# A multi-layer transformer block on one core: a first phase for eight tiles, with the loads and statistics of the other tiles inside the attention steps

**Profiler page.** One profiled execution on the slowest core, in us unless ns is written; L12 is line 12 of the kernel. 1 busy time (PEld: TensorE's weight loads), 2 busy tenths in 40 slices (PEclk: granted clock), 3 DMA queues, 4 the chain that ended last, 5 costly groups with the idle time before them and its releaser, 6 DMA issues. The chain is left out here.

```text
span 1765.9 us, 45940 instructions
## 1 busy us (share of the span) xinstructions
PE 1382.7 (78%) x11754; PEld 964.4 (55%) x11755; DVE 1394.5 (79%) x4523; ACT 782.7 (44%) x1901; POOL 1114.2 (63%) x1227
## 2 busy tenths in 40 slices
PE   3998888888871949999991687878778888577777
PEld 1655555555541547888880354555455555355555
DVE  5689888888865549888885688788788886799996
ACT  1555555455540214555550334444444444455553
POOL 2027777777776753444436777777777772577775
PEclk9999999899995969999995768777877778799998
DMA  5432222222211936777762222222222220000000
GB/s 180 115 131 69 64 67 68 64 67 65 68 53 45 234 101 188 216 218 217 217 195 69 64 65 64 64 62 64 65 62 64 65 62 14 0 18 18 18 16 26
DMA packets 218820, 155.53 MB, mean 88 GB/s; under 512 B 93954, under 2 KB 201860, under 8 KB 217860
## 3 DMA queue, kind: packets, MB, share of 16 engines
q0 software_dynamic: 31744, 65.08, 12.6%
q1 hardware_dynamic: 113268, 44.61, 9.4%
q10 hardware_dynamic: 73744, 45.09, 8.8%
HBM read 87.55 MB, written 67.11 MB: 88 GB/s over the span
## 5 line engine op out<-in xcount | busy, mean ns | idle before, releaser
L404 POOL DMA_INDIRECT rows<-rows_out,slot x384 | 370.5, 965 | 131.7 <-issue 125.0
L387 POOL DMA_INDIRECT rows_in<-to_send,slot x324 | 315.1, 973 | 96.4 <-issue 90.9
L484 PEld LDWEIGHTS pt_ps<-const_sb,probs 128*128 128x128 f32 x1024 | 118.2, 151 | 231.8 <-issue 224.8
L484 PE MATMUL pt_ps<-const_sb,probs 128*128 128x128 f32 x1024 | 179.8, 302 | 68.2 <-ACT probs_t L619 67.2
L1312 POOL DMA_DIRECT2D xin<-rows_in x224 | 122.8, 548 | 161.1 <-issue 150.4
L696 DVE SCALAR_TENSOR_TENSOR x_all<-rows,weights,x_all 128x128 f32 (+1 forms) x384 | 132.9, 346 | 74.9 <-DMA rows<-rows_out,slot 70.2
L649 ACT ACTIVATE probs<-score_ps 128x512 f32<-128x512 f32 x256 | 142.3, 595 | 111.5 <-PE score_ps L461 106.9
L913 DVE TENSOR_REDUCE neg_max<-score_ps 128x8 bf16<-128x512 f32 x256 | 169.2, 683 | 25.0 <-PE score_ps L451 23.4
L451 PE MATMUL score_ps<-k_sb,q_sb 64*64 64x512 f32 x1024 | 177.8, 773 | 0.0
L525 PE MATMUL b_ps<-v_sb,probs_t 128*64 128x18 f32 x4096 | 172.6, 219 | 6.0 <-ACT probs_t L639 0.2
L525 PEld LDWEIGHTS b_ps<-v_sb,probs_t 128*64 128x64 f32 x4096 | 148.1, 145 | 39.4 <-issue 23.9
(11 more groups left out here) (239 smaller groups left out, 3218.9 us busy)
## 6 DMA issues: line engine op xcount, KB each, us to landing
rows_out<-yout ACTq DMA_DIRECT2D x112, 256.0 KB, 2.7
cx<-in_ctx SPq DMA_DIRECT2D x256, 64.0 KB
xin<-rows_in SPq DMA_DIRECT2D x224, 64.0 KB, 2.0
xin<-rows_in POOLq DMA_DIRECT2D x224, 64.0 KB, 2.8
rows<-rows_out,slot POOLq DMA_INDIRECT x384
rows_in<-to_send,slot POOLq DMA_INDIRECT x324, 2.2
x_all<-in_x SPq DMA_DIRECT2D x4, 1024.0 KB, 9.8
rows_in<-zeros ACTq DMA_DIRECT2D x4, 1024.0 KB, 5.8
```

Of the source, the lines that this page charges most:

```text
L387: pool.indirect_dma_start(M["rows_in"][:, :], bass.IndirectOffsetOnAxis(ap=slot[:, s.k % 4, j:j + 1], axis=0), to_send[:, s.k % 4, :], Non ...
L404: pool.indirect_dma_start(rows[:, s.k % 2, j, :], None, M["rows_out"][:, :], bass.IndirectOffsetOnAxis(ap=slot4[:, s.k % 4, j:j + 1], axis ...
L484: mm = pe.transpose(pt_ps[:, c, :], probs[:, (s.k - 1) % 2, (4 * r + c) * P:(4 * r + c + 1) * P], ident)
```

**Starting point.**

| | before |
|---|---|
| median of 3 runs | 1764.48 us (1762.93 to 1764.91) |
| the profiled execution's own time | 1767.82 us |
| its span | 1765.9 us |
| mean granted TensorE clock in the span | 0.86 |
| busy share: PE, DVE, ACT, POOL | 78%, 79%, 44%, 63% |
| first operation of the first attention (VectorE) | 24.74 us |
| first transpose on TensorE | 26.71 us |

**Computes.**

```python
# x [128, 64, 128] f32, mask [128, 64, 64] int32, ctx [128, 64, 128] f32
def _layernorm(x, axis=-1):
    m, v = mean(x), var(x)
    return (x - m) / sqrt(v + 1e-5)

def _L0_xattn_ref(query, key, value, mask, ...):     # 16 heads of 8
    scores = Q K^T / sqrt(8)
    scores = where(mask == 0, -1e9, scores)
    return softmax(scores) V w_o^T

x = x + tanh(g_xattn[0]) * _L0_xattn_ref(_layernorm(x), ctx, ctx, mask, ...)
x = x + tanh(g_ffn[0])   * _L0_ffn_ref(_layernorm(x), ...)      # 64 experts, 6 per token
x = x + tanh(g_xattn[1]) * _L1_xattn_ref(_layernorm(x), ctx, ...)
x = x + tanh(g_ffn[1])   * _L1_ffn_ref(x, ...)                  # fp4 quantised
```

**Modification.** The setup phase loads x and the mask of tiles 0 to 7 only, takes their statistics and their mask bias, and ScalarE waits there for seven transfers; nine others (weights used later) are issued by SyncE and waited for in steps 7 and 11. Inside the first attention SyncE issues, behind the context of its steps 0, 1 and 2, x of tiles 8 to 31, x of tiles 32 to 63, and the mask of tiles 8 to 63. VectorE takes eight tiles' statistics per step in steps 1 to 3 and 5 to 8 (four at the start of the step, four between `neg_max` and `k_sb`), the variances in steps 4 and 9, and the mask bias in steps 5 and 6. GpSimd takes the two powers in steps 4 and 10. The scratch lies in the room of the experts' weights, whose load waits until it is free.

```diff
+X_CHUNKS = [(8, 32), (32, 64)]
+LATER = 9
 # attention, SyncE
                     for a in range(2):
                         sp.dma_start(cx[:, n.k % 2, :, a, :], src).then_inc(ctx_in.at(n), 16)
+                    if layer == 0 and s.const:
+                        for j, (lo, hi) in enumerate(X_CHUNKS):
+                            for t in range(lo, hi, EARLY):
+                                if s.s == j:
+                                    sp.dma_start(M["x_all"][:, t:t + EARLY, :], M["in_x"][:, t:t + EARLY, :])\
+                                        .then_inc(M["x_in"][j + 1], 16)
+                        for t in range(EARLY, T, EARLY):
+                            if s.s == 2:
+                                sp.dma_start(M["mask_int"][:, t:t + EARLY, :], M["in_mask"][:, t:t + EARLY, :])\
+                                    .then_inc(M["mask_in"][1], 16)
 # attention, GpSimd
+            def first_powers(j):
+                lo, hi = X_CHUNKS[j]
+                pool.wait_ge(M["var_done"], 2 + j)
+                nc.gpsimd.tensor_tensor(M["rstd0"][:, lo:hi, :], M["var0"][:, lo:hi, :],
+                                        M["minus_half"][:, 0:1].unsqueeze(1).to_broadcast([P, hi - lo, 1]),
+                                        ALU.pow).then_inc(rstd0_ready, 1)
             def body0(s):
+                if s.const and s.s in (4, 10):
+                    first_powers(s.s // 10)
...
-            if layer == 0:
-                nc.gpsimd.tensor_tensor(M["rstd0"][:, EARLY:T, :], M["var0"][:, EARLY:T, :], ..., ALU.pow)
 # attention, TensorE
+                if layer == 0 and s.const and s.s == EARLY + 2:
+                    pe.wait_ge(bias_done, 4)
+                if layer == 0 and s.const and s.s == NORM:
+                    pe.wait_ge(M["later_in"], 16 * LATER)
 # attention, ScalarE
                 if layer == 0 and s.const and s.s == PLACE:
+                    act.wait_ge(bias_done, 4)
+                    act.wait_ge(M["var_done"], 1 + len(X_CHUNKS))
                     act.dma_start(M["wgu"][:, :, :], M["in_wgu"]).then_inc(M["wgu_in"], 16)
 # attention, VectorE
+            def rest_of_setup(s, half):
+                if not s.const:
+                    return
+                for j, (lo, hi) in enumerate(X_CHUNKS):
+                    first = 4 * j + 1
+                    steps = (hi - lo) // EARLY
+                    if first <= s.s < first + steps:
+                        if s.s == first and half == 0:
+                            dve.wait_ge(M["x_in"][j + 1], 16 * steps)
+                        t0 = lo + EARLY * (s.s - first) + EARLY // 2 * half
+                        for t in range(t0, t0 + EARLY // 2):
+                            v.bn_stats(M["stats0"][:, t, :], M["x_all"][:, t, :]).then_inc(M["stats_done"], 1)
+                    if s.s == first + steps and half == 0:
+                        dve.wait_ge(M["stats_done"], hi)
+                        first_variances(v, then, M, lo, hi).then_inc(M["var_done"], 1)
+                if s.s == 5 and half == 0:
+                    dve.wait_ge(M["mask_in"][1], 16 * (T - EARLY) // EARLY)
+                if 5 <= s.s < 7:
+                    n = (T - EARLY) // 4
+                    lo = EARLY + n * (2 * (s.s - 5) + half)
+                    bias_of(v, M, lo, lo + n).then_inc(bias_done, 1)
+                if s.s == PICK and half == 0:
+                    dve.wait_ge(M["later_in"], 16 * LATER)
             def body(s):
+                if layer == 0:
+                    rest_of_setup(s, 0)
                 ...                      # norms, routing, neg_max of both halves
                 routing(s, 3)
+                if layer == 0:
+                    rest_of_setup(s, 1)
                 if lag(s, z + 1):
                     ...                  # k_sb
 # setup phase
+        first = [(M["w"][0][n][:, :], A[f"w0{n}"]) for n in "qkvo"]
+        first += [g_xattn, g_ffn, bq]                                  # issued by ScalarE, behind const
+        later = [gate_w, gate_bias, bk, bv, sgu, sd, w1q, w1k, w1v]    # issued by SyncE
 (SyncE)
-            for j in range(4):
-                sp.dma_start(M["x_all"][:, j * Q4:(j + 1) * Q4, :], A["x"][:, j * Q4:(j + 1) * Q4, :])\
-                    .then_inc(x_in[j], 16)
-            sp.dma_start(mask_sb[:, :, :], A["mask"]).then_inc(mask_in, 16)
+            sp.dma_start(M["x_all"][:, 0:EARLY, :], A["x"][:, 0:EARLY, :]).then_inc(M["x_in"][0], 16)
+            sp.dma_start(M["mask_int"][:, 0:EARLY, :], A["mask"][:, 0:EARLY, :]).then_inc(M["mask_in"][0], 16)
+            for dst, src in later:
+                sp.dma_start(dst, src).then_inc(M["later_in"], 16)
 (VectorE)
-            for j in range(4):
-                dve.wait_ge(x_in[j], 16)
-                for t in range(j * Q4, (j + 1) * Q4):
-                    v.bn_stats(stats0[:, t, :], M["x_all"][:, t, :]).then_inc(stats_done, 1)
-            ...                          # mean and variance of 64 tiles, seven operations
+            dve.wait_ge(M["x_in"][0], 16)
+            for t in range(EARLY):
+                v.bn_stats(M["stats0"][:, t, :], M["x_all"][:, t, :]).then_inc(M["stats_done"], 1)
+            dve.wait_ge(M["stats_done"], EARLY)
+            first_variances(v, then, M, 0, EARLY).then_inc(M["var_done"], 1)    # the same seven
...
-            v.tensor_scalar(M["bias"][:, :, :], mask_sb[:, :, :], 0.0, MASKED, ALU.is_equal, ALU.mult)
+            bias_of(v, M, 0, EARLY)                                             # the same on 8 tiles
```

More of the change, by code:

```diff
@@ L316, in attention_phase @@
             seen = M["seen"]
-            rstd0_ready = sem("rstd0_ready")
+            rstd0_ready, aggr_done, bias_done = (sem(n) for n in ("rstd0_ready", "aggr_rest", "bias_done"))
             n_xn2 = ev("n_xn2", NORM)
@@ L407, in body1 @@
                             .then_inc(gathered.at(s), 16)
-            if layer == 0:
-                nc.gpsimd.tensor_tensor(M["rstd0"][:, EARLY:T, :], M["var0"][:, EARLY:T, :],
-                                        M["minus_half"][:, 0:1].unsqueeze(1).to_broadcast([P, T - EARLY, 1]),
-                                        ALU.pow).then_inc(rstd0_ready, 1)
             run_steps(pool, (FIRST_LOOP, T), LAST, body0 if layer == 0 else body1)
@@ L866, in norm_first @@
                 if layer == 0:
-                    if s.const and s.s == EARLY:
-                        dve.wait_ge(rstd0_ready, 1)
+                    for j, (lo, _) in enumerate(X_CHUNKS):
+                        if s.const and s.s == min(lo, FIRST_LOOP - 1):
+                            dve.wait_ge(rstd0_ready, j + 1)
                     norm_to(s, xn[:, b, :], at_tile(x_all, s), at_tile(M["mean0"], s),
@@ L883, in norm_second, with then @@
                 norm_to(s, xn2[:, b, :], at_tile(x_all, s.back(NORM)), mean_var[:, u, 0:1], rstd[:, u, :], n_xn2)
+            made = [0]
+            def then(ins):
+                made[0] += 1
+                ins.then_inc(aggr_done, 1)
+                dve.wait_ge(aggr_done, made[0])
+            def rest_of_setup(s, half):
[21 more added lines that the diff above has]
+                    dve.wait_ge(M["later_in"], 16 * LATER)
             def body(s):
                 b = s.k % 2
+                if layer == 0:
+                    rest_of_setup(s, 0)
                 if layer == 0 and s.const and s.s == z:
@@ L998, in _, with first_variances, bias_of @@
             run_steps(dve, (FIRST_LOOP, T - U if layer == 0 else T), LAST, body)
+def first_variances(v, then, M, lo, hi):
+    stats0, apart = (M[n][:, lo:hi, :] for n in ("stats0", "apart"))
+    even, odd = stats0[:, :, 1:2], stats0[:, :, 4:5]
+    mean0, var0 = M["mean0"][:, lo:hi, :], M["var0"][:, lo:hi, :]
+    then(v.tensor_tensor(mean0, even, odd, ALU.add))
+    then(v.tensor_scalar(mean0, mean0, 0.5, None, ALU.mult))
+    then(v.tensor_tensor(apart, even, odd, ALU.subtract))
+    then(v.scalar_tensor_tensor(out=apart, in0=apart, scalar=0.25, in1=apart, op0=ALU.mult, op1=ALU.mult))
+    then(v.tensor_tensor(var0, stats0[:, :, 2:3], stats0[:, :, 5:6], ALU.add))
+    then(v.scalar_tensor_tensor(out=var0, in0=var0, scalar=1.0 / D, in1=apart, op0=ALU.mult, op1=ALU.add))
+    return v.tensor_scalar(var0, var0, EPS, None, ALU.add)
+def bias_of(v, M, lo, hi):
+    return v.tensor_scalar(M["bias"][:, lo:hi, :], M["mask_int"][:, lo:hi, :], 0.0, MASKED, ALU.is_equal, ALU.mult)
 def setup_phase(nc, M, A):
@@ L1005, in sem @@
             return ctx.enter_context(nc.semaphore(name))
[L1007 to L1011, removed]
+        first_in, const_in, made, rstd_done, aggr_done = (
+            sem(n) for n in ("first_in", "const_in", "made", "rstd_done", "aggr_done"))
         g_sb = ctx.enter_context(nc.sbuf_tensor("g_sb", [P, 4], F32))
         bq_sb = ctx.enter_context(nc.sbuf_tensor("bq_sb", [P, 1], F32))
-        stats0 = ctx.enter_context(nc.sbuf_tensor("stats0", [P, T, 6], F32))
-        var0 = M["var0"]
```

(42 more changed lines are left out.)

**Effect.** The edit saved 0.51% of the run time.

| | before | after |
|---|---|---|
| median | 1764.7 us (1762.93 to 1766.97, 4 runs) | 1755.38 us (1753.05 to 1757.20, 4 runs) |
| ratio | | 0.9949, 95% interval 0.9934 to 0.9964 |
| the profiled execution's own time | 1767.82 us | 1756.05 us |
| its span | 1765.9 us | 1754.2 us |
| mean granted TensorE clock | 0.860 | 0.857 |

The change makes the kernel 9.3 us faster (0.5%), where 8.5 us were forecast. The timeline of the changed kernel answers to the earlier trace rows; the columns are the same (start, duration, operation, idle time before it and what ended it).

The account below looks back on a forecast made before the run. The prediction took VectorE and the transfer of x to bound the kernel until the first attention, and TensorE behind it. 14.0 - 3.0 - 0.8 - 1.7 = 8.5 us gained, so 1764.5 - 8.5 = 1756 us, range 1750 to 1762.

Parts of the forecast that it names:

- What is saved at the start: First phase: with eight tiles in front the first attention starts at 10.7 instead of 24.7 us, a gain of 14.0 us.
- What is given back: First attention's steps: three losses of 3.0, 0.8 and 1.7 us are taken off the 14.0 us gained at the start.
- 3.0 us for the wait in step 1: Head of step 1: VectorE waits for tiles 8 to 31, landing 6.8 us behind the attention's start; 3.0 us lost.
- 0.8 us in step 2: Step 2: four statistics between `neg_max` and `k_sb` delay `k_sb`, for which TensorE already waits; 0.8 us lost.
- 1.7 us in steps 3 and 5 to 8: Steps 3 and 5 to 8: 1.7 us lost, with the bias adding 0.6 us per half in two of them.
- The way to a slower kernel: First attention: VectorE's whole new 17 us lie on the steps' chain beside the 3.0 us wait, 1770.5 us; slower: chance 0.04.

Follow-up runs that it names:

- second profile of the kernel before: The kernel before, unedited, executed and profiled once more: 1768.68 us in one run.
- second profile of the changed kernel: The changed kernel, unedited, executed and profiled once more: 1758.71 us (1756.13 to 1760.65), ratio to the kernel before 0.9958 (0.9947 to 0.9969).

**Why the prediction came out near, and which of its terms were wrong.**

**What is saved at the start: right but for 0.6 us.** The forecast said that the first phase is bound by the statistics of 64 tiles and by the loads, that with eight tiles the attention starts at 10.7 instead of 24.7 us, and that the 14.0 us saved reach the end but for what the steps give back. Measured, it starts at 11.29 us, 13.45 us earlier. This early start is the main cause of the measured gain of 9.3 us. With 69 more statistics at the end of the first phase, so that the attention started at 24.17 us with all else as changed (the late start, below), the kernel took 1769.09 us against 1755.38, and was 0.18% slower than the kernel before (interval 0.06 to 0.31%): without the early start there is no gain.

The missing 0.6 us have two parts. The eight tiles of x were used from 5.19 us and not from 4.5, so that the power ended at 10.38 us and not at 9.8. And ScalarE, whose wait the sum left out, had to wait until 10.70 us for its last small transfer. In the second profile of the kernel before, where the power ended last (at 24.18 us), the attention began 0.54 us behind it; I estimate from this that ScalarE's wait cost 11.29 - (10.38 + 0.54) = 0.4 us.

ScalarE's transfers are also what the forecast's account of the kernel before lacks. There the power of eight tiles ended at 23.99 us, and ScalarE had its last small transfer, a weight of the second attention, by 24.15. The two paths ended together, so I estimate that fewer statistics alone, with the same transfers, would have left the start near 24.7 us. That the change also takes nine such transfers out of ScalarE's wait is as much a part of the gain; this is read from the trace, as no run has one half of the change without the other.

**What is given back: the sum came out, in part by luck.** The forecast had 3.0 + 0.8 + 1.7 = 5.5 us. The first profiles of both kernels show 5.5 us (13.45 us ahead at the attention's start, 7.91 us ahead in step 12, by the start of `k_sb`, an operation of VectorE that is made once per step), but the second profiles show 4.05 us (85.69 and 81.64 us from the attention's start to step 12). The terms:

- *3.0 us for the wait in step 1 until tiles 8 to 31 have landed.* The mechanism is there and the term was too small. The tiles land 7.8 us behind the attention's start and not 6.8, and with the statistics `k_sb` of step 1 loses 3.84 us (3.81 in the second profiles). With all work of the first phase left out of the steps and the wait kept, it lost 2.3 us, so 2.3 us are the wait and 1.5 us the statistics. With the tiles issued in the first phase the wait fell from 5.83 to 1.89 us, but the attention started 2.29 us later, TensorE waited 2.12 us for its first context, and the time stayed (1756.07 us).
- *0.8 us in step 2, because four statistics stand between `neg_max` and `k_sb`.* TensorE's wait for `k_sb` there rose from 0.83 to 1.60 us, as the step said, and fell back to 0.83 when they were moved to the step's start. The lead fell by only 0.31 us from step 1 to step 2 (9.61 to 9.30), since a part of the scores of step 2 ran fast (1.47 us against 1.92); in the second profiles, with 1.99 us in both, it fell by 0.76.
- *1.7 us in steps 3 and 5 to 8.* This is the step that failed. The lead fell by 1.38 us in step 3 alone: 0.8 us are four statistics again (from the scores' end to `k_sb` it took 2.09 us instead of 1.32), and 0.6 us are a slower TensorE. From step 4 to step 12 it fell by 0.32 us in all (54.62 against 54.30 us), although VectorE was busy 14.26 of 15 us in 45 to 60 us: its idle time had been real room. In the second profiles, from step 2 to step 12, nothing was given back (96.96 - 29.20 = 67.76 us against 106.36 - 38.08 = 68.28).

**What the sum has no term for: TensorE's own speed in the first steps.** The sum took it to be the same before and after. Both kernels have a stretch at half speed there, but how long it lasts changes from one execution to the next. In step 3 of the changed kernel, with the granted clock at 0.50 in 30 to 35 us (1.2 of 2.4 GHz), eight score matmuls took 1.99 us, where they take 1.09 us at full speed; in the kernel before they took 1.86 us. From step 2 to step 4 the changed kernel took 14.24 and 13.14 us in its two profiles, the kernel before 13.17 and 13.96. Three variants in which TensorE was at full speed from step 2 on all took 11.5 us: the late start, whose steps are exactly the changed kernel's, the one without the work, and the one with the work all at the steps' start. So in that stretch it is TensorE's speed that sets the time and not VectorE's work. The slow stretch cost the first profile of the changed kernel 2.7 us (14.24 - 11.54). But the kernel before has such a stretch too: from step 2 to step 4 the changed kernel is 1.1 us slower than it in the first profiles, and 0.8 us faster in the second.

With TensorE equally fast in both, the work itself costs 2.2 us: 82.98 us with it (the late start) and 80.76 us without it from the attention's start to step 12. By the times the work costs more, 14.1 - 9.0 = 5.1 us (ratios 0.9920 and 0.9949), but their intervals overlap (0.9895 to 0.9945 and 0.9934 to 0.9964), the kernel without the work computes with other values from there on, and the two profiles differ by 5.5 us, of which 3.2 us lie between the changed kernel and the late start.

The Trainium skill, page "TensorE: Matmul & The Clock Gate", section "Part 1: The HAM clock gate", says that TensorE begins at 1.2 GHz until activity releases it, and that the same kernel gets there at different points in different runs. The traces agree: the first matmuls of every profile are at half speed, and the first fast scores began 10.4, 11.8 and 12.1 us behind TensorE's first operation in three variants, while a second profile of the kernel before still had half speed 15.6 us behind it, where its first had been fast in part.

**Three things stay open.** First, whether the changed kernel brings the long slow stretch itself: both its profiles had it (to about 36 and 34 us), as had both of the kernel before and the one with the tiles issued in the first phase, while the late start with the same steps didn't; that many profiles don't decide. Second, whether the order of the work matters: with all of it at the steps' start the ratio to the kernel before was 0.9932 (0.9909 to 0.9954), against 0.9949 (0.9934 to 0.9964) as changed, and between two profiles with an equally fast TensorE the order was worth 0.5 us up to step 12. Third, what the wait in step 1 costs when TensorE is equally fast with and without it, for no profile has the kernel before with a fast TensorE.

**The way to a slower kernel,** all of about 17 us of new VectorE work on the chain of the steps, did not happen. The work measured 14.8 us (VectorE was busy 63.29 us from the attention's start to step 12 in the late start, 48.46 in the kernel before), and 2.2 us of it showed.

**Behind the first attention** nothing of the change acts, but its lead wandered: it was 7.5 us at that attention's end, 11.5 at the second attention's start and 11.7 at the end in the first profile of the changed kernel, and 7.8, 8.9 and 9.6 us in the second, each against the first profile of the kernel before. The ratio 0.9949 (0.9934 to 0.9964) is 9.0 us (6.4 to 11.6); a second comparison of the same two kernels gave 0.9958 (0.9947 to 0.9969), so 7.4 us (5.5 to 9.4). The forecast gain of 8.5 us lies in both intervals. That the forecast of 1756 us met 1755.38 within 0.6 us is closer than the runs can measure, and in that sense luck.

**What to carry to other kernels.**

Work that holds up the first matmul and can be spread over the first steps of a pipeline is worth moving if the engine that takes it has idle time there: here a start 13.45 us earlier cost 2.2 us of work that showed and a wait for transfers of 2.3 us. Look at every engine that the first phase waits for, not only the busiest: ScalarE's small transfers landed within 0.2 us of the power's end in the kernel before. Price such a move by the start of one operation per step against the same step before, and look where the lead falls. Check the durations of equal matmuls in the first steps too: whether TensorE is at half or at full speed there moved step 4 by 1.6 to 2.7 us, as much as the work that was being moved showed. Such a difference need not reach the end: the variant with the work all at the steps' start was 11.4 us ahead in step 12 of its profile and 8.4 us at the end.

**What the runs showed of the hardware that was not expected.**

- TensorE was still at half speed 10 to about 23 us behind its first operation, by variant and execution (in one profile with a faster stretch between), also where the record of the granted clock shows 1.00: in the second profile of the changed kernel eight score matmuls took 1.99 us at 25.12 us, granted 1.00 in 20 to 30 us (TensorE was busy 5.89 of these 10 us), and 1.09 us in step 4. The durations of equal matmuls tell more than the record.
- With three transfers of 0.5 MB issued by SyncE behind its own, the last small transfer of ScalarE landed by 12.99 instead of 10.70 us, although it had been issued first (at 4.25 us, SyncE's from 6.26 us on).
- 1.5 MB issued from 12.27 us on were usable at 19.08 us, 6.8 us later, with 2 MB of the next tiles issued behind them from 14.75 us on.
